# AdaLN block on 8 cores: first attention half reads the folded key weights on chip, x is loaded later, the last modulation block moves into the first expert stage

### Which function is being tuned?

```
mod = silu(c) @ wmod                      # six vectors of 1024: sa, ca, ga, sb, cb, gb
ga, gb = sign(.) * max(|.|, 0.25)
h = layernorm(x) * (1 + ca) + sa
q, k, v = split(h @ W_qkv + b_qkv)
s = (q @ k^T) / sqrt(C * 256), kept where 0 <= i - j < 256
x = x + ga * layernorm(s @ v)
h = layernorm(x) * (1 + cb) + sb
e0 = (silu(h @ sw_w1) * (h @ sw_w3)) @ sw_w2
e1 = gelu(sym @ c1 + .) @ c2 + .,  sym = ((h @ eq + .) @ mwv + .) @ mwo + .
e2 = two layernorms around syn = h @ ce_syn, attn = (syn @ cwv) @ cwo, and a relu FFN
e3 = gelu(h @ ml_w1 + .) @ ml_w2 + .
x = x + gb * (top-2 of 4 experts, weighted by a softmax over the router's two logits)
```

### Which lines change?

- Half 0's keys take their weights from m0 where the product leaves it, in `hbufs` (`image["m0"]`), and not through four ring loads. The load of mwv, which overwrites `hbufs`, waits for half 0's last key group.
- x of half 0 is loaded after the first half of synL has landed, and not after kT. The first 8 attention steps go with the second block of f1t, and no longer with the first; the next 2 with m2's first block.
- Half 0's h2 is written straight into `hbuf`.
- `modulation(40, 48)` is run inside the first expert stage, after its 24th pair of groups; that stage takes half 0 of chunks 0 and 1 first, then half 1 of both.

```diff
+        def hidden_order(q, part):
+            order = [(c, n) for c in range(16) for n in range(2)]
+            if q == 0 and part == 0:
+                order[1], order[2] = order[2], order[1]
+            return order
...
                             if i < 8:
-                                if i % 2 == 0:
+                                if hh == 0 and i == 0:
+                                    t.wait_ge(S["act"], C.at("act", ("m0", 1, 7)))
+                                if hh == 0:
+                                    w = image["m0"][:, i // 2, :, :]
+                                elif i % 2 == 0:
                                     w = weights((hh, "m0", i // 2), 256)
...
-            product("f1t", cwv, synL, range(1), a, 8)
+            product("f1t", cwv, synL, range(1), a, 0)
             part_weight("synL", 1)
-            product("f1t", cwv, synL, range(1, 2), a, 2)
+            product("f1t", cwv, synL, range(1, 2), a, 8)
...
-            product("m2", f1t, "cwo", range(1), a, 0, synL)
+            product("m2", f1t, "cwo", range(1), a, 2, synL)
...
             product("m1", e2t, "c1", range(1, 4), a, 24)
-            modulation(40, 48)
...
+                    for tick, (c, n) in enumerate(hidden_order(q, part)):
...
+                        if part == 0 and c == 0 and q == 0:
+                            t.wait_ge(S["act"], C.at("act", (n, "h2", 7)))
+                        elif part == 0 and c == 0:
+                            t.wait_ge(S[f"h2load{n}"], 16 * q)
...
+                        if part == 0:
+                            router(tick)
+                            if q == 0 and tick == 23:
+                                modulation(40, 48)
+                        next(work, None)
...
-                            out = hbuf[:, fc, half(1)] if hh == 1 else hA[:, fc, :]
+                            out = hbuf[:, fc, half(hh)] if hh <= 1 else hA[:, fc, :]
...
                     if nm == "mwv":
                         g.wait_ge(S["m0st"], 16)
+                        g.wait_ge(S["mm"], C.at("mm", (0, "k", 7)))
...
-            y.wait_ge(S["kTld3"], 16)
+            y.wait_ge(S["synLld0"], 16)
             for i in range(4):
                 load_x(0, i)
             attended(0)
-            y.wait_ge(S["mm"], C.at("mm", "t1m"))
-            load_h2(0, 0)
             attended(1)
```

More of the change, by code:

```diff
@@ L339, in attention @@
                                       lambda k: hA[:, k, :], key)
-                                if i % 2 == 1:
+                                if hh and i % 2 == 1:
                                     release((hh, "m0", i // 2))
@@ L561, in e0_hidden @@
                 def e0_hidden(part):
-                    for c in range(16):
-                        if c % 2 == 0:
-                            i = part * 8 + c // 2
+                    for tick, (c, n) in enumerate(hidden_order(q, part)):
+                        i = part * 8 + c // 2
+                        if c % 2 == 0 and n == 0:
                             w1, w3 = weights((q, "w1", i), 256), weights((q, "w3", i), 256)
                         off = (c % 2) * 128
[L567 to L581, removed]
@@ new lines, in e0_hidden @@
+                        if part == 0 and c == 0 and q == 0:
+                            t.wait_ge(S["act"], C.at("act", (n, "h2", 7)))
+                        elif part == 0 and c == 0:
+                            t.wait_ge(S[f"h2load{n}"], 16 * q)
+                        for nm, w, sem in (("u1", w1, "act"), ("u3", w3, "dve")):
+                            key = (q, nm, part, c, n)
+                            group(take("F", key, sem), lambda k: w[:, k, off:off + 128],
+                                  lambda k: hbuf[:, k, half(n)], key)
@@ L583, in out_stage @@
+                        if c % 2 == 1 and n == 1:
+                            release((q, "w1", i))
+                            release((q, "w3", i))
+                        if part == 0:
[3 more added lines that the diff above has]
+                        next(work, None)
                 def out_stage(nm, part, last_hidden):
@@ L702, in attention @@
                             s.wait_ge(S["dve"], C.at("dve", "ca"))
-                        if st == 10 and hh:
-                            s.wait_ge(S["h2st"], 16 * (hh if hh == 1 else hh - 1))
+                        if st == 10 and hh >= 3:
+                            s.wait_ge(S["h2st"], 16 * (hh - 2))
                         for fc in (2 * st - 20, 2 * st - 19):
@@ L748, in attention @@
                         s.wait_ge(S["dve"], C.at("dve", "cb"))
-                    if st == 44 and hh == 1:
+                    if st == 44 and hh <= 1:
                         s.wait_ge(S["mm"], C.at("mm", "t1m"))
@@ L799, in scalar @@
             store_images("m0", 4, hbufs[:, :])
-            product("f1t", range(1), a, 8, f1t)
-            product("f1t", range(1, 2), a, 2, f1t)
-            product("m2", range(1), a, 0)
+            product("f1t", range(1), a, 0, f1t)
+            product("f1t", range(1, 2), a, 8, f1t)
+            product("m2", range(1), a, 2)
             product("m2", range(1, 2), a, 4)
@@ L817, in scalar @@
             store_images("m1", 8, acc16[:, 0:16384])
-            s.wait_ge(S["dve"], C.at("dve", ("mod", 47)))
-            s.activation(gsign[:, 3, :], modc[:, 40:48], AF.Abs).then_inc(
-                S["act"], sig(("gate", 1)))
             def ffn(q):
@@ L859, in ffn @@
                 for part in range(2):
[L860 to L872, removed]
+                    for tick, (c, n) in enumerate(hidden_order(q, part)):
+                        key = (q, "u1", part, c, n)
+                        i = 2 * c + n
+                        s.wait_ge(S["mm"], C.at("mm", key))
+                        if part or i >= 4:
+                            b = part * 32 + i - 4
+                            s.wait_ge(S["dve"], C.at("dve", (q, "u", b // 32, b % 32 // 2, b % 2)))
+                        s.activation(stmp[:, i % 4, :], P[bank_of[key]][:], AF.Silu).then_inc(
+                            S["act"], sig(key))
+                        if part == 0:
+                            router(tick)
+                            if q == 0 and tick == 25:
+                                s.wait_ge(S["dve"], C.at("dve", ("mod", 47)))
+                                s.activation(gsign[:, 3, :], modc[:, 40:48], AF.Abs).then_inc(
+                                    S["act"], sig(("gate", 1)))
+                        next(work, None)
                     for i in range(16):
@@ L1127, in vector @@
             high_low("be", vecs[:, V_EQB, :])
-            run(a, 10)
+            run(a, 8)
             modulation(0, 8)
@@ L1143, in vector @@
                     S["dve"], sig(("bv", h)))
+            run(a, 2)
             column(("b2", 0), b2c[:, 0:4], vecs[:, V_CEBO, 0:4], 4)
@@ L1180, in vector @@
                     run(a, 4)
-            modulation(40, 48)
-            gate_column(1, 40, DC_GB)
             def ffn(q):
@@ L1324, in ffn @@
                 for part in range(2):
[L1325 to L1337, removed]
+                    for tick, (c, n) in enumerate(hidden_order(q, part)):
+                        i = 2 * c + n
+                        v.wait_ge(S["act"], C.at("act", (q, "u1", part, c, n)))
+                        v.wait_ge(S["mm"], C.at("mm", (q, "u3", part, c, n)))
+                        key = (q, "u", part, c, n)
+                        v.tensor_mul(u[:, c, half(n)], stmp[:, i % 4, :],
+                                     P[bank_of[q, "u3", part, c, n]][:]).then_inc(
+                            S["dve"], sig(key))
+                        C.value["dve", (q, "u3", part, c, n)] = C.now["dve"]
+                        if part == 0:
+                            router(tick)
+                            if q == 0 and tick == 23:
+                                modulation(40, 48)
+                            if q == 0 and tick == 27:
+                                gate_column(1, 40, DC_GB)
+                        next(work, None)
                     out_stage("w2", part, 0, None)
@@ L1446, in attended @@
                         load_x(hh + 1, i)
-                if hh == 1:
+                if hh <= 1:
                     return
@@ L1453, in load_h2 @@
             def load_h2(q, n):
-                y.wait_ge(S["h2st"], 16 * (2 * q + n if q else 1))
+                y.wait_ge(S["h2st"], 16 * (2 * q + n - 1))
                 y.dma_start(out=hbuf[:, :, half(n)], in_=h2_sc[2 * q + n].rearrange(
```

### Where does the old version spend its time?

The page is one execution under the profiler, slowest core; times in us unless marked ns, Lnnn a source line. Parts: engine busy times, 40 slices in busy tenths (PEclk is TensorE's granted clock), DMA queues, the critical chain, the costliest instruction groups (busy, mean ns, idle before and its releaser), DMA issues.

```text
span 4020.0 us, 54151 instructions; the slowest of 8 cores (4003.6 to 4020.0 us)
## 1 busy us (share of the span) xinstructions
PE 3915.9 (97%) x19652; PEld 1806.6 (45%) x19652; DVE 1505.1 (37%) x3001; ACT 1092.4 (27%) x1666; POOL 320.4 (8%) x602
## 2 busy tenths in 40 slices
PE   6888999999999999999999999999999999999999
PEld 2444444444444444444444444444444444444444
DVE  1244354552241345462241436263142322331342
ACT  2243323241312323241222223232231111032301
POOL 1100000000000000000000000000000000000000
PEclk8999999999999999999999999999999999999999
DMA  9885755434455554534445545434444743334443
GB/s 172 147 173 112 178 107 113 98 92 75 76 98 113 134 94 116 100 105 77 76 95 103 149 84 131 90 110 75 79 74 74 178 76 72 84 74 75 77 75 79
DMA packets 125646, 412.86 MB, mean 103 GB/s; under 512 B 11593, under 2 KB 25293, under 8 KB 123086
## 3 DMA queue, kind: packets, MB, share of 16 engines
q0 software_dynamic: 91488, 318.81, 43.8%
q1 hardware_dynamic: 31072, 81.79, 5.8%
q10 hardware_dynamic: 2830, 8.81, 0.7%
HBM read 636.92 MB, written 49.28 MB: 171 GB/s over the span
## 4 chain that ended last, share of the span: by engine, by line
PE 94%; DMA 3%; DVE 1%; issue 1%; another core or an unknown queue 0%; ACT 0%; POOL 0%; DVEq 0%; ACTq 0%; POOLq 0%; SPq 0%
PE p L305 54%; PE p L595 27%; PE p L657 5%; PE p L424 4%; PE p L384 1%; DMA wring<-wmod 1%; DMA xz<-x_fm 1%; DMA wring<-wv 1%; DMA wring<-eqT 1%; DMA wring<-qT 0%; PE p L312 0%; PE p L456 0%; PE p L558 0%; PE p L313 0%
## 5 line engine op out<-in xcount | busy, mean ns | idle before, releaser
L305 PE MATMUL p<-hbuf,wring 128*128 128x512 bf16 x7680 | 1684.4, 380 | 11.6 <-DVE w L1291 6.1
L305 PEld LDWEIGHTS p<-hbuf,wring 128*128 128x128 bf16 x7680 | 748.4, 98 | 912.7 <-issue 27.6
L595 PE MATMUL p<-u,wring 128*128 128x512 bf16 x5120 | 1109.3, 379 | 0.0
L595 PEld LDWEIGHTS p<-u,wring 128*128 128x128 bf16 x5120 | 501.0, 98 | 604.1
L844 ACT ACTIVATE u<-p,vecs_s 128x512 bf16<-128x512 f32 x384 | 262.8, 688 | 929.8 <-PE p L305 929.8
L1331 DVE TENSOR_TENSOR u<-stmp,p 128x512 bf16<-128x512 bf16 x256 | 176.1, 688 | 684.3 <-PE p L305 602.2
L305 PE MATMUL p<-xz,wring 128*128 128x512 bf16 x1536 | 332.8, 379 | 0.0
L868 ACT ACTIVATE stmp<-p 128x512 bf16<-128x512 f32 x256 | 151.8, 596 | 621.1 <-PE p L305 568.4
L1217 DVE SCALAR_TENSOR_TENSOR gtmp<-p,vecs_s,grow 128x512 f32<-128x512 f32 x192 | 144.2, 751 | 468.4 <-PE p L595 354.9
L1214 DVE TENSOR_TENSOR gtmp<-p,grow 128x512 f32<-128x512 f32 x192 | 132.6, 690 | 466.1 <-PE p L595 462.1
L1196 DVE SCALAR_TENSOR_TENSOR acc<-gtmp,dcols,acc 128x512 f32<-128x512 f32 x384 | 283.3, 743 | 0.0
(11 more groups left out here) (181 smaller groups left out, 2174.7 us busy)
## 6 DMA issues: line engine op xcount, KB each, us to landing
wring<-w POOLq DMA_DIRECT2D x192, 512.0 KB, 7.0
wring<-ml POOLq DMA_DIRECT2D x128, 512.0 KB, 5.9
wring<-m_sc POOLq DMA_DIRECT2D x80, 512.0 KB, 4.2
wring<-f POOLq DMA_DIRECT2D x64, 512.0 KB, 5.5
wring<-c POOLq DMA_DIRECT2D x40, 512.0 KB, 6.1
xz<-x_fm SPq DMA_DIRECT2D x32, 512.0 KB, 7.3
wring<-wv POOLq DMA_DIRECT2D x32, 512.0 KB, 12.0
x_sc<-xz SPq DMA_DIRECT2D x8, 2048.0 KB, 7.3
```

The lines of the kernel that those rows point to most:

```text
L305: m = t.matmul(p[:, cols], lhs(k), rhs(k), start=k == 0, stop=k == n - 1)
L595: m = t.matmul(p[:], w[:, k, :], u[:, k, half(n)], start=k == 0, stop=k == 15)
```

### What were the times without the change?

| what | value |
|---|---|
| time before, median of 3 (lowest to highest) | 4252.14 us (4023.41 to 4273.56) |
| the profiled execution's own time | 4021.77 us |
| its span, slowest core (all cores 4003.6 to 4020.0) | 4020.0 us |
| mean granted TensorE clock per core | 0.989 to 0.991 |
| PE busy | 3915.9 us, 97% |
| VectorE / ScalarE busy | 1505.1 us, 37% / 1092.4 us, 27% |
| chain that ended last: PE / DMA | 94% / 3% |
| DMA queues | 412.86 MB |

### What did the forecast say?

TensorE was taken to bound the kernel nearly everywhere, with the change acting in startup load waits. Terms of 9, 11 and 2 us sum to 22 us off 4021.77 us: 4000 us, range 3984 to 4018 us.

### What happened to the run time?

New time over old: 0.9943, so faster.

The kernel after takes 3999.75 us (median of 6 runs), the kernel before 4025.27 us on the same chip. The ratio is 0.9943, with a 95% interval of 0.9931 to 0.9954: 0.57% less, clear of noise, and well within 2%. The medians quoted for both contain executions in which one die's clock was lower; the ratio is of executions without that. The profiled execution took 3998.99 us, against 4021.77 us.

The account below looks back on a forecast made before the run.

Parts of the forecast that it names:

- last modulation block moved: Ahead of the first expert stage: 3.5 us of ScalarE waits go, half 2's x is reached sooner; 2 us net.
- second term: Loads behind half 0's keys: 2.1 MB fewer shorten the backlog, against eqT and wmod waits of 19.5 us; 11 us.
- first term: Startup: half 0's x leaves the queue ahead of synL, whose 19.1 us wait shrinks to about 8; 9 us counted.
- the allowance for what comes back: Second f1t block: x must land there, among ScalarE's squares between evacuations; of about 11.5 us, 9 us are counted.
- The way to the other side: x lands late, ScalarE holds product banks, half 2's x stalls the expert stage 10 us more; all given back, 4026 us.
- off the path: Half 0's h2 round trip: said not to lie on the path that sets the time; no size given.

Follow-up runs that it names:

- e2t: Not a run: a product stage of the kernel, after 16 modulation columns; its first matmul starts at 248.8 us before, 229.9 after.
- e1t: Not a run: a product stage of the kernel that needs mwv and eqT; its first matmul starts at 195.8 us before, 189.0 after.

### Why the sum was right and two of its terms were not

The time was forecast as 4000 us and came out at 3999.75 us. The sum was 22 us, and the cores' median span fell by 22.8 us. But it came from other places than forecast, and the terms' errors cancelled, so that the number came out this close by luck. Each term was measured by taking its part of the change back alone, and reading how much later PE then reached the first down projection of the first expert stage (w2), in the median of the cores (for the modulation block counted from half 1's keys):

| term | forecast | measured at the first down projection |
|---|---|---|
| x of half 0 loaded later | 9 us | 2.4 us |
| half 0's keys read on chip | 11 us | 13.8 us |
| last modulation block moved | 2 us | 5.9 us |

Two executions of the same code differ by some 2 us in such a median: so the 2.4 us are not told from nothing, and that the terms add up to 22.1 us, against a lead of 22.9, confirms no more than their size.

**The main cause: 2.1 MB less to load while the DMA engines are the limit.** The keys' weights lie on chip already, and reading them there takes four loads out of GpSimd's queue. From 150 us on the DMA engines are busy (share 0.92 to 1.10 in each 10 us of the kernel before) until the last modulation weights ahead of the product e2t land at 247 us, so bytes are time there. With these loads put back through the ring, e2t started at 245.6 us instead of 229.9, and the first down projection 13.8 us later (11.4 us later than in another kernel on the same chip). With the same four loads made into an unused buffer that nobody reads, and no ring slot taken, e2t started at 241.6 us: the bytes alone account for 11.7 of the 15.7 us. The rest is the ring: with the key weights in four of its eight slots, only two of the later loads could be issued behind them, and from 140 to 150 us the DMA engines were at a share of 0.36 to 0.63 on the eight cores before, and at 0.97 to 1.06 after. They stood idle for some 4 us for want of a free slot. The prediction's second term, 11 us for these loads (up to 11.5, from 2.1 MB at 182 GB/s), held in mechanism and size, 2.8 us or less too small. The idle DMA engines were not in it, nor was PE's clock: in the kernel before, slowest core, the first 32 matmuls of the product e1t, after a wait of 6.95 us, took 9.36 us, and in the kernel after, without the wait, 7.07 us. The prediction also said that the new wait of mwv's load on the last key group costs little; the load was issued at 160.5 us, before the 163.0 of the kernel before.

**The term that was too large: x.** It was right that x's loads held up synL: the first block of the product f1t started 15.0 us sooner. They were not ahead of it in a queue, though, as the first term had it. In the kernel before, synL was issued 20 us before x, on another queue:

```profile
8.38 1.77 POOL L1408 DMA_DIRECT2D acc<-synL  x2
28.52 3.14 SPq L1433 DMA_DIRECT2D xz<-x_fm  x4
```

and the two shared the DMA engines. The step that failed was the allowance for what comes back: 2.5 us of 11.5 by the forecast, 12.4 us of 15.0 as measured. PE's lead was down to 2.6 us by the next stage. x and synL's second half now share the DMA engines while f1t's first block runs, so PE waited 5.15 us for that half; then x itself came too late for the layer norm statistic at the end of the second block, 7.16 us. Both have to be there before the modulation starts, so the bytes were only put in another order ahead of the same point. The prediction named x's landing and ScalarE's squares between the product's evacuations as the cost. It was the landing: PE had finished the block at 89.8 us, x's last quarter landed at 93.2 us after ScalarE and VectorE had stood idle 6.9 us for it, and its squares and sums were ready at 96.9. With x back in its old place the first down projection started 2.4 us later.

**The term that was too small: the modulation block.** The waits ahead of the expert stage (3.5 us for ScalarE on the slowest core) and the block's own matmuls came off, 5.3 us, and some 2 us were paid later inside the stage, as forecast. The step that failed was that PE, being early, would then wait longer for half 2's x. It waited less, 1.9 us instead of 4.0, since x landed sooner too. The block's four loads had held four of the eight ring slots; when they came free just as x was issued, six loads of w went out beside x. Without the block's loads it was two: x's slowest load took 16.0 to 18.8 us to land on the eight cores, with them 22.4 to 31.5. With the block back in its old place, three of six cores stalled there, one for 7.38 us; with the block there but its loads left out, none of the four that were at full clock in this stretch did. By the first down projection the loads cost 2.2 us in the median of the cores and 5 to 9 us on those that stalled, the block's waits and matmuls 3.7 us. The order of the first groups, which the change also alters, is worth 0.8 us at the router and nothing at the first down projection.

The way to the other side, 4026 us by x landing too late in both places, happened in half: the first x did come late and took back nearly all of its term, the second did not. That half 0's h2 no longer goes to DRAM and back was called off the path; no run tried it alone. In the kernel before it left after e2t had started, so that it can't have a part in the lead up to there:

```profile
266.49 0.34 SPq L1450 DMA_DIRECT2D h_sc<-hA  x1
276.65 0.61 SPq L1455 DMA_DIRECT2D hbuf<-h_sc  x1
```

### What carries over to other kernels?

In a stretch where the DMA engines never rest, count bytes ahead of the point where PE last waits: bytes that disappear are time, and bytes that only change places ahead of that point are not, however much the first wait shrinks. Look at the DMA share just ahead of that stretch too, 10 us at a time: a mean of 0.93 over 40 us of the kernel before hid 10 us at 0.58, in which a full ring let the engines stand idle. Follow a gain to the next stage and the one after before it is counted. And a load can cost more than its own wait: one that holds ring slots until late sends its successors out in a bunch, beside whatever is needed next.

### What did the runs show of the hardware that had not been expected?

A wait costs more than its length, because PE restarts at a low clock. The timeline of PE in the kernel before, slowest core, has 64 matmuls of one shape twice:

```profile
69.79 16.66 PE L424 MATMUL p<-acc,u 128*128 128x512 bf16 x64 [19.08 <-DMA acc<-synL]
...
86.72 13.98 PE L424 MATMUL p<-acc,u 128*128 128x512 bf16 x64
```

After 19.08 us of idleness they take 2.68 us more than in a run without a gap. The granted clock (the third number from the end) was 0.50 while PE stood idle and for its first matmuls after, and then 1.00:

```profile
65.00:69.80 4.80, 0.01 (x1) 0.04 (x2) 0.00 (x0) 0.00 (x0) 0.00 (x0) 0.50 1.13 173
69.80:72.00 2.20, 2.20 (x6) 0.83 (x7) 0.00 (x0) 0.00 (x0) 0.00 (x0) 0.50 1.20 142
78.00:86.00 8.00, 8.00 (x39) 3.63 (x37) 4.07 (x10) 5.07 (x10) 0.00 (x0) 1.00 1.02 164
```

The Trainium skill, page "TensorE: Matmul & The Clock Gate", section "Part 1: The HAM clock gate (the "warmup" mystery)", has an idle array at 1.2 GHz and a busy one at 2.4 GHz; shares of 0.50 and 1.00 agree with those two levels.

A short wait pays this too. In the kernel after PE waited only 3.73 us for synL, and the same 64 matmuls took 15.66 us, 1.68 more than without a gap; after the 5.15 us for synL's second half they took 15.50. The split of one long wait for synL into two thus gave nothing of the clock's part back: 2.7 us before, 3.2 us after. A wait that goes altogether gives back both: that of 6.95 us for eqT in the kernel before was followed by 32 matmuls that took 2.29 us more than they do without it, so its end was worth 9.2 us.
